# Attention and feed-forward layer with 16 heads: the value products of a head group made in one visit of TensorE instead of four

## The edit

The four blocks of value products of a head group are issued one behind the other in slot 10, and no longer one in each of the slots 7, 8, 9 and 10. The instructions themselves, their number and their operands are the same, and the other engines' programs stay as they are.

```diff
-PV_SLOT = 7
+PV_SLOTS = (10,)
+PV_CHUNKS = ((0, 1, 2, 3),)
 ...
-                        if PV_SLOT <= slot < PV_SLOT + TT:
-                            pv_block(t, tv, g, slot - PV_SLOT)
+                        if slot in PV_SLOTS:
+                            for kb in PV_CHUNKS[PV_SLOTS.index(slot)]:
+                                pv_block(t, tv, g, kb)
```

## The computation

```python
h = _layernorm(x) * (1 + ca) + sa
q, k, v = proj(h, Wq), proj(h, Wk), proj(h, Wv)        # 16 heads, 16 channels each
scores = (q_r @ k_r^T + q_i @ k_i^T) / sqrt(8)         # causal, 512 x 512 for a head
probs = softmax(where(causal, scores, -inf))
out = concat(probs @ v_r, probs @ v_i)
x = x + ga * (out @ Wo)
h = _layernorm(x) * (1 + cb) + sb
x = x + gb * ffn(h)
```

## Where the time went without the edit

| | |
|---|---|
| time, median of 3 runs | 464.95 us |
| span of the profiled execution (its own time was not kept) | 461.9 us |
| granted TensorE clock, mean over the span | 0.947 |
| TensorE (PE) busy | 395.9 us (86%) |
| VectorE (DVE) busy | 343.3 us (74%) |
| ScalarE (ACT) busy | 292.0 us (63%) |
| GpSimd (POOL) busy | 206.9 us (45%) |
| value products (L459), PE busy | 96.9 us in 1024 instructions |

### Its profile

One profiled execution on the slowest core, in us unless ns is written; L12 is line 12 of the kernel. 1 busy time (PEld: TensorE's weight loads), 2 busy tenths in 40 slices (PEclk: granted clock), 3 DMA queues, 4 the chain that ended last, 5 costly groups with the idle time before them and its releaser, 6 DMA issues. The chain is left out here.

```text
span 461.9 us, 9637 instructions
## 1 busy us (share of the span) xinstructions
PE 395.9 (86%) x2844; PEld 200.2 (43%) x2844; DVE 343.3 (74%) x1360; ACT 292.0 (63%) x606; POOL 206.9 (45%) x395
## 2 busy tenths in 40 slices
PE   2656786999899998999899989998999899989735
PEld 2332422344444554455445544545454445443323
DVE  5667585688898879887988888888888698851122
ACT  1240382677587768776787768785878486757311
POOL 6341243255455545455544644564555335425310
PEclk9985597999999999999999999999999999998985
DMA  3135345235532373327422662256325632100000
GB/s 120 40 103 182 131 139 202 99 104 179 197 116 99 123 243 139 102 94 240 180 92 92 205 221 99 92 180 227 103 82 170 220 106 80 56 3 25 23 1 23
DMA packets 48727, 56.95 MB, mean 123 GB/s; under 512 B 5688, under 2 KB 42552, under 8 KB 48696
## 3 DMA queue, kind: packets, MB, share of 16 engines
q1 hardware_dynamic: 48696, 56.58, 36.4%
HBM read 28.91 MB, written 25.69 MB: 118 GB/s over the span
## 5 line engine op out<-in xcount | busy, mean ns | idle before, releaser
L775 DVE CUSTOM_DVE_ANT_0 sq<-sq,causal 128x512 f32<-128x512 f32 (+3 forms) x512 | 241.2, 512 | 57.4 <-PE sq L444 55.2
L580 ACT ACTIVATE probs<-st 128x384 f32<-128x384 f32 (+1 forms) x384 | 197.3, 530 | 97.7 <-PE st L421 94.5
L421 PE MATMUL st<-q_stack,k_stack 99*128 99x512 bf16 (+3 forms) x512 | 136.8, 309 | 24.4 <-DMA q_stack<-shift_T 13.9
L444 PE MATMUL sq<-k_stack,q_stack 96*128 96x512 bf16 (+3 forms) x512 | 136.6, 311 | 9.7 <-DMA k_stack<-parts 3.7
L421 PEld LDWEIGHTS st<-q_stack,k_stack 99*128 99x128 bf16 x512 | 42.6, 98 | 127.4 <-ACT probs L580 81.1
L459 PE MATMUL po<-probs,v_ones 128*32 128x512 f32 (+3 forms) x1024 | 96.9, 453 | 0.9 <-POOL probs L939 0.9
L939 POOL TENSOR_SCALAR_AFFINE_SELECT probs<-probs 128x512 f32<-128x512 f32 x128 | 77.8, 635 | 44.3 <-PEq L546 44.3
L775 DVE DVE_READ_ACCUMULATOR2_ANT max_row<- 128x1 f32 x512 | 73.3, 143 | 0.0
L444 PEld LDWEIGHTS sq<-k_stack,q_stack 96*128 96x128 bf16 x512 | 45.6, 100 | 35.4 <-DVE max_row L775 14.5
L954 POOL TENSOR_TENSOR parts<-rest,parts 128x512 bf16<-128x512 f32 x32 | 37.0, 1157 | 39.7 <-ACT parts L675 39.7
L918 POOL TENSOR_SCALAR shift<-max_row 128x16 bf16<-128x16 f32 x32 | 8.3, 259 | 67.8 <-PEq L552 67.3
(11 more groups left out here) (90 smaller groups left out, 411.8 us busy)
## 6 DMA issues: line engine op xcount, KB each, us to landing
stacks_dram<-parts SPq DMA_DIRECT2D x30, 384.0 KB, 3.2
q_stack<-stacks_dram SPq DMA_DIRECT2D x30, 384.0 KB
k_stack<-stacks_dram SPq DMA_DIRECT2D x30, 384.0 KB
stacks_dram<-parts SPq DMA_DIRECT2D x30, 256.0 KB, 3.5
stacks_dram<-parts SPq DMA_DIRECT2D x30, 128.0 KB, 3.6
x_in<-in_x_dram SPq DMA_DIRECT2D x8, 256.0 KB, 2.8
x_res<-in_x_dram SPq DMA_DIRECT2D x8, 256.0 KB, 2.7
out_dram<-y SPq DMA_DIRECT2D x8, 256.0 KB, 2.7
```

Source lines behind the costliest of these rows:

```text
L421: last = nc.tensor.matmul(ps[:, at:at + N - kb * P], lhsT=k_stack[0:SHIFTED, pg, h, kb * P:(kb + 1) * P], rhs=q_stack[0:SHIFTED, pg, h, kb ...
L444: last = nc.tensor.matmul(ps[:, at:end], lhsT=q_stack[0:STACK, g, h, qb * P:(qb + 1) * P], rhs=k_stack[0:STACK, g, h, 0:(qb + 1) * P], sta ...
L580: nc.scalar.activation(probs[:, pg % 2, h, lo:hi], st_bank[slot % ST][:, 0:hi - lo], ACT.Exp, scale=SCALE).then_inc(exp_done, 1)
L775: last = nc.vector.tensor_tensor_reduce(out=row, in0=row, in1=causal[:, N - (qb + 1) * P:N], scale=1.0, scalar=LOWEST, op0=ALU.add, op1=AL ...
```

## Expected

TensorE was taken as the limit, except in slots 7 to 10, where it waits for ScalarE. Up to 0.7 us net loss in three groups over eight iterations, 17 us, was cut to 7 us: 472 us, range 456 to 483.

## Timing with the edit

The edit cost 1.9% of the run time.

The kernel with the one visit takes 473.09 us (470.93 to 477.74), against 464.55 us for the kernel before, 8.5 us more. The ratio is 1.0193, with a 95% interval of 1.0126 to 1.0259: slower, though the interval leaves open whether by 2%. Ratios and their intervals leave out runs of a slower state (over 1.5% above the fastest run of the same kernel), so they can differ a little from the quotient of two medians.

A forecast was written before the change was run, and what follows sets the result against it.

The forecast's parts named there:

- TensorE sets the pace: Steady stretch: TensorE is the limit, busy 45.92 us of a 47.70 us iteration; VectorE 40.80, ScalarE 35.93.
- Three visits fewer save 0.44 us a group: Start and end of visits: about 0.15 us fixed each, 14 us over 32 groups if TensorE stays the limit.
- TensorE waits up to 1.1 us at slot 10's first unit in groups 0 to 2: Slot 10: ScalarE needs 2.75 us, TensorE arrives after some 1.6; net loss up to 0.7 us in three groups.
- ScalarE is sometimes ahead by then, so under half of the worst case: Groups 0 to 2: of 17 us over eight iterations, somewhat under half is lost, 7 us.
- the forecast's 7 us: Whole kernel: net loss expected, somewhat under half of the 17 us from three groups in eight iterations.
- In group 3 the output product covers ScalarE: Group 3, slot 8: the output product gives ScalarE time there; no size given.
- Time saved in group 3 runs into the wait for the row shifts: Next group's start after group 3: that wait is 1.13 us already, so the saving is worth little.
- The sum: Whole kernel: waits less savings cost 7 us, giving 472 us; chance 0.60 for slower by over 0.3%.
- The strongest way to the other side: ScalarE and VectorE catch up during the burst, waits under 0.2 us, about 455 us; faster by over 0.3%: 0.30.
- A burst as such: Experiments' rival: the long visit starves other engines wherever it lies, 473 us for slots 9 and 7; no chance given.

## Afterwards

### Why the prediction was right

The forecast was 472 us (456 to 483), slower; the kernel took 473.09. The main cause is the one it named: without value products in slots 7 to 9, TensorE gets to units of scores whose bank ScalarE hasn't read yet, and waits there before it begins the long visit. Over an iteration, slots 7 to 10 have 4.2 us of waits (0.96, 1.49, 0.97 and 0.82 us in groups 0 to 3; the length from slot 7's first score unit to slot 11's, less the shortest lengths seen) against 2.8 us saved. When one copy of ScalarE was moved from ahead of the exponential that slot 10 waits for to behind it, group 1 became 0.69 us shorter and the kernel took 466.40 us (ratio to the four visits 1.0028, and 1.0193 before that move). That shows the cause for group 1; for the other groups it rests on the lengths of their slots and on where the visit was moved.

- TensorE sets the pace: right. In an iteration of 47.7 us before, only 1.9 us of waits are listed for it (1.1 us for the row shifts, 0.8 us for exponentials), and its new waits made the iteration longer, 48.80 us; VectorE has the same 40.8 us of work in both.
- Three visits fewer save 0.44 us a group: right in kind, too small. It was 0.70 us, since slots 7 to 10 of groups 0 to 2 take 4.54 us before and, with no wait, 3.84. The term counted only the fixed part behind a visit, 0.15 us. A visit also costs on entry: before, the 512-column visit starts 0.25 us after the score unit ahead of it, and the next score unit of that shape starts after 0.17 us where no visit lies between, so about 0.08 us a visit. Three times 0.15 + 0.08 us is 0.69. The Trainium skill says in "TensorEngine Tiling (Array Packing)", section Key Properties, that a change of tiling mode drains the engine. The visits (32 columns of the array for a head) lie between score units over the whole array, so the fixed part agrees with that, though no run here took the change of mode away alone.
- TensorE waits up to 1.1 us at slot 10's first unit in groups 0 to 2: right in kind and about in size, 0.96, 1.49 and 0.97 us, but only 0.45, 0.81 and 0.01 us of it lie there. The rest lies ahead of the units of slots 8 and 9, whose banks belong to the same ring of two.
- ScalarE is sometimes ahead by then, so under half of the worst case: not so; the waits come in every iteration, but the larger saving made up for it. That the sum came out near is in part luck: two errors of opposite sign, 2.8 us saved in an iteration and not 1.8, and 4.2 us of waits, where the forecast's 7 us stand for about 2.2 (0.9 us of loss in each of eight iterations, and 1.3 us saved in three groups). Measured was a loss of 1.09 us in each of six iterations.
- In group 3 the output product covers ScalarE: wrong. That product itself waits for a copy of ScalarE which stands behind the exponential of slot 7 (the copy runs from 174.49 us for 0.58 us, the product starts at 175.17), and slots 7 to 10 have 0.82 us of waits (with the visit moved to slot 7, slot 8 takes 2.13 us and not 2.96). Group 3 gained nothing there (6.45 us, before 6.33).
- Time saved in group 3 runs into the wait for the row shifts: right, and it works both ways. Here the lateness of group 3 was taken out of it (1.30 us in slot 11 instead of 1.64); when the exponentials of slots 6 to 8 were made shorter, it took 0.81 us back.
- The sum: 4.2 - 2.8 - 0.3 = 1.1 us an iteration, the measured 48.80 - 47.71. Only six iterations have all the work, which makes 6.5 us. In the profiled executions the two behind them, with less work, took 44.33 and 21.96 us (to the last score unit), and 44.10 and 21.25 before, 0.9 us more. Of the 8.5 us measured about 1 us isn't placed.

The strongest way to the other side, waits under 0.2 us, didn't come: no group had under 0.8 us. A burst as such isn't slow: with the one visit issued in slot 9 the kernel took 463.35 us, 0.4% under the four visits (interval 0.04% to 0.8%). With it issued in slot 7 the kernel took 471.04 us, and the waits came behind the visit: ScalarE ran dry for 1.42 us in it and was behind afterwards. Neither move changed TensorE's instructions; what changed is which score units and which of ScalarE's copies come ahead of the visit and behind it. The granted clock was 1.00 in the iterations whose profile is compared, but in the profiled execution of the kernel after it fell to 0.50 for 6.8 and 3.4 us in two others, which cost about 4 us there. How much of the 8.5 us between the medians the clock makes isn't shown.

### What to carry to other kernels

Work that an engine spreads over several steps also gives its neighbours time in each of these steps; before gathering it, work out from one timeline whether the neighbour that frees the buffers can keep up in the steps that are left bare, its copies in program order included. Of the three places tried here the best was just ahead of the step that had waited longest in one group, and not the start of the stretch; so look at what the slow neighbour has to do in the first steps behind the gathered work as well. A reader whose buffers are two deep is late by one copy put ahead of the wrong instruction, though it is idle for a quarter of the time.

### What was not expected of the hardware

- Four heads' value products in 32 columns of the array each, one block of keys behind the other, run through without a gap between blocks: 2.30 us from the visit's start to the next unit for 1280 columns, where the four separate visits take 1.00 + 0.78 + 0.57 + 0.36 = 2.71 us. One visit of the four costs 0.21 us for 128 columns and 0.15 us once.
- Moving a copy of 0.61 us by two slots on an engine that is busy for 35 of 48.7 us brought 0.69 us in that group. The Trainium skill's "Perfetto Trace Analysis", section Optimizing Scalar/DVE Operations, says that where ScalarE isn't saturated but makes bubbles on other engines, breaking up its instructions may let work finish sooner. No run here broke one up. Exponentials cut to 128 columns, with the rest of their work left out, brought 0.23 us in that group, and the order of the instructions 0.69 us.
